# First norm of a fused token-mixing, attention and feed-forward kernel: VectorE sums the channel blocks ahead of the averaging product, and the value products are reordered

### Which function is being tuned?

```python
def _layernorm(x, axis=-1, eps=1e-05):
    m = jnp.mean(x, axis=axis, keepdims=True)
    v = jnp.var(x, axis=axis, keepdims=True)
    return (x - m) / jnp.sqrt(v + eps)

# S4D: K = 2 Re(sum_n Cc * exp(dtA * l)), l = 0..1023
h = _L0_tok_ref(log_dt, x, B, inv_A_real, A_imag, 1024)
h = h + _L0_attn_ref(_layernorm(h), w_qkv, b_qkv, w_out, b_out)
h = h + _L0_ffn_ref(_layernorm(h), gate_w, base_w, base_b, lora_A, lora_B)
# attention: qkv = einsum('bsd,od->bso', x, w_qkv) + b_qkv
```

### Which lines change?

VectorE adds the 8 channel blocks of h, and later of the squares, into a 128x128 tile (`gather`), and TensorE averages with one product in place of eight. For chunks 4 and 5 GpSimd leaves its two products apart, and TensorE accumulates both in PSUM. The padding products are fewer. VectorE's low part of weight unit 2 is cut into four pieces among the steps of the norm. ScalarE's copies, casts, squares and roots, and TensorE's value projections, take another order. VA.1's first 8 products stand ahead of the last 8 of VB.0.

```diff
...
+UNSUMMED = (4, 5)
...
             for r, (G, E) in enumerate(((G1, E1), (G2, E2))):
                 ins = ptt(out=w[:, r, :, :, :], in0=spread(G[:, :, chunk(k)].rearrange("p c s -> p s c"), 3, NA),
                           in1=spread(E[:, :, chunk(k)].rearrange("p a s -> p s a"), 2, CB), op=ALU.mult)
-            link(ins)
-            ins = ptt(out=w[:, 0, :, :, :], in0=w[:, 0, :, :, :], in1=w[:, 1, :, :, :], op=ALU.add)
+            if k not in UNSUMMED:
+                link(ins)
+                ins = ptt(out=w[:, 0, :, :, :], in0=w[:, 0, :, :, :], in1=w[:, 1, :, :, :], op=ALU.add)
             ins.then_inc(parts, 1)
         for u_early in (0, 1, 3):
             weight_low_pool(nc, pool, M, S, u_early)
...
+        def gather(source, h, n):
+
+            nc.vector.tensor_reduce(out=M.gathered[:, n, :].rearrange("p (c s) -> p c s", c=CB),
+                                    in_=half_of(source, h).rearrange("p d c s -> p c s d"), axis=AX.X, op=ALU.add).then_inc(gathered, 1)
+
+        def gather_tokens(h):
+            dve.wait_ge(freed, NCH if h else NCH // 2)
+            gather(M.H, h, 2 * h)
+
+        def gather_squares(h):
+            dve.wait_ge(squared, h + 1)
+            gather(M.sq, h, 2 * h + 1)
+
         def mean_off(h):
             dve.wait_ge(averaged, h + 1)
             tt(half_of(M.cen, h), half_of(M.H, h),
@@ -569,15 +595,22 @@
         multiply(5)
         wrap(6)
         wrap(7)
+        gather_tokens(0)
         mean_off(0)
         multiply(6)
+        gather_squares(0)
         multiply(7)
         scale(0)
         dve.wait_ge(filled, NCH)
         low_part(0)
+        gather_tokens(1)
         mean_off(1)
-        weight_low_dve(nc, dve, M, S, 2)
+        weight_low_piece(nc, dve, M, S, 2, 0)
+        weight_low_piece(nc, dve, M, S, 2, 1)
+        gather_squares(1)
+        weight_low_piece(nc, dve, M, S, 2, 2)
         scale(1)
+        weight_low_piece(nc, dve, M, S, 2, 3)
         low_part(1)
 
     @block.scalar
@@ -660,20 +693,20 @@
         leave(0, 2)
         rounds(6)
         sines(5)
+        rounds(7)
         leave(2, 2)
-        rounds(7)
         sines(6)
         sines(7)
         nc.scalar.activation(M.spare[:, :], M.phase[:, 0:1], ACT.Sqrt)
         square(0)
+        weight_high(nc, act, M, S, 1)
+        root(0)
         leave(4, 2)
-        root(0)
-        weight_high(nc, act, M, S, 1)
         leave(6, 1)
         leave(7, 1)
         weight_high(nc, act, M, S, 2)
+        square(1)
         weight_high(nc, act, M, S, 3)
-        square(1)
         weight_high(nc, act, M, S, 4)
         weight_high(nc, act, M, S, 5)
         root(1)
@@ -693,11 +726,9 @@
                                        channels(E1, h)[:, q * NA // 2:(q + 1) * NA // 2, :], start=True, stop=True)
             ins.then_inc(swapped, 1)
 
-        def average(source, h, into, done):
-            for d in range(DK):
-                ins = nc.tensor.matmul(into[h], M.mean_w[:, :], source[:, d, :, h * HS:(h + 1) * HS],
-                                       start=(d == 0), stop=(d == DK - 1))
-            ins.then_inc(done, 1)
+        def average(n, into, done):
+            pe.wait_ge(gathered, n + 1)
+            nc.tensor.matmul(into[n // 2], M.mean_w[:, :], M.gathered[:, n, :], start=True, stop=True).then_inc(done, 1)
 
         def free_bank(k):
 
@@ -719,10 +750,12 @@
             for q in range(SC // 2):
 
 
-                for e in range(2):
-                    both = W[k % NW][:, 0, 2 * q + e, :, :].rearrange("p c a -> p (c a)")
-                    ins = nc.tensor.matmul(out_at(k)[e * NB:(e + 1) * NB, q, :, :], V[k % NV][:, :, 2 * q + e], spread(both, 1, 2),
-                                           start=True, stop=True, tile_position=(0, e * NB))
+                last = 1 if k in UNSUMMED else 0
+                for part in range(last + 1):
+                    for e in range(2):
+                        both = W[k % NW][:, part, 2 * q + e, :, :].rearrange("p c a -> p (c a)")
+                        ins = nc.tensor.matmul(out_at(k)[e * NB:(e + 1) * NB, q, :, :], V[k % NV][:, :, 2 * q + e], spread(both, 1, 2),
+                                               start=(part == 0), stop=(part == last), tile_position=(0, e * NB))
             ins.then_inc(filled, 1)
 
         for n in range(WARM_UP):
@@ -735,30 +768,23 @@
         short_products(0, 2)
         products(0)
         swap_halves(1)
-        for k in range(1, 5):
-            if k == 4:
-                short_products(4, 3)
+        for k in range(1, 4):
             products(k)
-        short_products(5, 5)
-        pe.wait_ge(freed, 4)
+        products(4)
+        short_products(5, 3)
         pe.wait_ge(summed, NCH)
-        average(M.H, 0, mean_at, averaged)
+        average(0, mean_at, averaged)
         products(5)
-        short_products(6, 4)
-        pe.wait_ge(squared, 1)
-        average(M.sq, 0, var_at, varied)
-        short_products(6, 3)
+        average(1, var_at, varied)
         products(6)
-        short_products(7, 4)
         products(7)
+        pe.wait_ge(freed, 6)
 
         def last_average():
-            pe.wait_ge(freed, NCH)
-            average(M.H, 1, mean_at, averaged)
+            average(2, mean_at, averaged)
 
         def last_variance():
-            pe.wait_ge(squared, 2)
-            average(M.sq, 1, var_at, varied)
+            average(3, var_at, varied)
 
         def turn_h():
 
@@ -1108,17 +1134,18 @@
             nc.tensor.transpose(banks[:, Z_BANK[c], 0:P], z[:, c, :], M.ident[:, :]).then_inc(z_filled, 1)
 
 
-        project("VA.0", 0, DK)
+        project("VA.0", 0, 2 * DK)
         M.last_average()
-        project("VA.0", DK, DK + DK // 2)
-        project("VB.0", 0, DK)
-        project("VA.0", DK + DK // 2, 2 * DK + DK // 2)
+        project("VA.0", 2 * DK, 2 * DK + DK // 2)
+        project("VB.0", 0, DK + DK // 2)
         M.last_variance()
-        project("VB.0", DK, 2 * DK)
+        project("VB.0", DK + DK // 2, 2 * DK)
         project("VA.0", 2 * DK + DK // 2, ALL3)
         M.turn_h()
+        project("VA.1", 0, DK)
         project("VB.0", 2 * DK, ALL3)
-        for name in ACC[2:6]:
+        project("VA.1", DK, ALL3)
+        for name in ACC[3:6]:
             project(name, 0, ALL3)
         project("K1", 0, HALF3)
         pe.wait_ge(M.h_turned, 2 * CB)
```

More of the change, by code:

```diff
@@ L117, in __init__ @@
         self.first = R("ln_first_reciprocal", [P, 2, P])
+        self.gathered = R("ln_gathered", [P, 4, P])
         self.spare, self.magic = R("spare", [P, 1]), R("round_and_quarter", [P, 2])
@@ L185, in weight_low_dve, with weight_low_piece @@
     nc.vector.tensor_tensor(M.low[k][:, :], M.raw[k][:, :], M.high[k][:, :].bitcast(F32), ALU.subtract).then_inc(S.w_low_d, 1)
+def weight_low_piece(nc, dve, M, S, u, n):
+    k, piece = slot_of(u), slice(n * POOL_PIECE, (n + 1) * POOL_PIECE)
+    dve.wait_ge(S.w_high, u + 1)
+    ins = nc.vector.tensor_tensor(M.low[k][:, piece], M.raw[k][:, piece], M.high[k][:, piece].bitcast(F32), ALU.subtract)
+    if n == UNIT // POOL_PIECE - 1:
+        ins.then_inc(S.w_low_d, 1)
 def wait_unit(pe, S, u):
@@ L255, in s4d_and_norm @@
     averaged, centred, squared, varied = sem("ln_averaged"), sem("ln_centred"), sem("ln_squared"), sem("ln_varied")
+    gathered = sem("ln_gathering")
     rooted, newton, scaled = sem("ln_rooted"), sem("ln_newton"), sem("ln_scaled")
```

### What does the profiler show before the change?

How to read it: one execution, slowest core, us unless ns; L and a number is a source line. 1 busy time by engine, 2 the same in 40 slices (tenths; PEclk the granted TensorE clock), 3 DMA queues, 4 the chain that set the end, 5 groups by cost and what they waited for, 6 DMA issues and landing times.

```text
span 208.8 us, 4180 instructions; the slowest of 8 cores (208.1 to 208.8 us)
## 1 busy us (share of the span) xinstructions
PE 187.6 (90%) x1497; PEld 160.1 (77%) x1497; DVE 133.1 (64%) x401; ACT 140.9 (67%) x343; POOL 148.2 (71%) x127
## 2 busy tenths in 40 slices
PE   0096099999999999999999999999999999999994
PEld 0041056899988889998999998998877788888894
DVE  3999989967577790144446687787864464862511
ACT  6999989999789452646888599599779318530000
POOL 4000899999999999994759979998997954940000
PEclk9999859999999999999999999999999999999999
DMA  6980500000396055900699922911990023000112
GB/s 141 286 287 8 198 3 0 3 3 2 111 292 203 0 171 148 286 3 3 201 270 303 330 110 71 294 42 20 286 285 26 0 66 138 2 0 0 64 40 100
DMA packets 4628, 25.02 MB, mean 120 GB/s; under 512 B 640, under 2 KB 1024, under 8 KB 2048
## 3 DMA queue, kind: packets, MB, share of 16 engines
q1 hardware_dynamic: 4608, 24.76, 38.8%
HBM read 23.71 MB, written 1.05 MB: 119 GB/s over the span
## 4 chain that ended last, share of the span: by engine, by line
PE 80%; DVE 16%; issue 1%; DMA 1%; ACT 0%; DVEq 0%; ACTq 0%
PE banks L980 33%; PE banks L1044 11%; PE banks L1084 11%; PE banks L724 5%; PE banks L698 3%; PE banks L1008 3%; PE banks L999 3%; PE banks L711 2%; PE banks L1026 2%; PE banks L1065 2%; DVE banks L460 2%; PE banks L1016 1%; PE banks L1101 1%; DVE s_v L513 1%; DMA s_pack<-pack 1%
## 5 line engine op out<-in xcount | busy, mean ns | idle before, releaser
L178 POOL TENSOR_TENSOR w_low<-w_raw,w_high 128x512 fp32r<-128x512 f32 x72 | 97.4, 1391 | 12.8 <-ACT w_high L163 12.8
L163 ACT CAST w_high<-w_raw 128x2048 fp32r<-128x2048 f32 x20 | 37.7, 1899 | 0.0
L378 POOL TENSOR_TENSOR s_w<-s_g,s_e 128x512 f32<-128x512 f32 x16 | 22.1, 1403 | 18.2 <-DVE s_g L505 18.2
L980 PE MATMUL banks<-x_high,w_low 128*128 128x256 f32 x128 | 33.0, 294 | 0.0
L980 PE MATMUL banks<-x_high,w_high 128*128 128x256 f32 x128 | 31.4, 282 | 0.0
L1193 ACT ACTIVATE at_scores<-at_scores,at_minima 128x128 f32<-128x128 f32 x64 | 24.8, 389 | 5.9 <-DVE at_minima L1296 5.9
L980 PEld LDWEIGHTS banks<-x_high,w_low 128*128 128x128 f32 x128 | 24.3, 190 | 1.4 <-issue 1.2
L687 PE MATMUL banks<-mean_w 128*128 128x512 f32 x14 | 10.2, 891 | 16.1 <-DVE s_r L429 10.5
L980 PEld LDWEIGHTS banks<-x_high,w_high 128*128 128x128 f32 x128 | 24.4, 191 | 0.1
L687 PEld LDWEIGHTS banks<-mean_w 128*128 128x128 f32 x14 | 3.8, 288 | 20.9 <-issue 20.9
L980 PE MATMUL banks<-x_low,w_high 128*128 128x256 f32 x128 | 17.9, 283 | 0.0
(11 more groups left out here) (208 smaller groups left out, 424.1 us busy)
## 6 DMA issues: line engine op xcount, KB each, us to landing
w_raw<-weights SPq DMA_DIRECT2D x20, 1024.0 KB, 7.9
out<-ff_result SPq DMA_DIRECT2D x3, 256.0 KB, 3.1
ff_lora_a_gate<-la_gate SPq DMA_DIRECT2D x1, 544.0 KB, 7.6
at_out_b<-out_b SPq DMA_DIRECT2D x1, 512.0 KB, 3.2
ff_base_b<-base_b SPq DMA_DIRECT2D x1, 512.0 KB, 5.9
ff_lora_b<-lora_bt SPq DMA_DIRECT2D x1, 512.0 KB, 8.7
s_pack<-pack SPq DMA_DIRECT2D x1, 448.0 KB, 4.3
out<-ff_result SPq DMA_DIRECT2D x2, 128.0 KB, 1.8
```

What stands on the lines that cost most here:

```text
L163: nc.scalar.copy(M.high[k][:, :], M.raw[k][:, :]).then_inc(S.w_high, 1)
L178: ins = nc.gpsimd.tensor_tensor(out=M.low[k][:, piece], in0=M.raw[k][:, piece], in1=M.high[k][:, piece].bitcast(F32), op=ALU.subtract)
L378: ins = ptt(out=w[:, r, :, :, :], in0=spread(G[:, :, chunk(k)].rearrange("p c s -> p s c"), 3, NA), in1=spread(E[:, :, chunk(k)].rearrange ...
L980: ins = nc.tensor.matmul(*operands, start=(m == 0), stop=(m == ALL3 - 1))
```

### What were the times without the change?

| | before |
|---|---|
| median of 3 timed runs | 210.56 us |
| profiled execution | 210.5 us |
| its span on the profiled (slowest) core | 208.8 us |
| PE busy | 187.6 us (90%) |
| DVE, ACT, POOL busy | 133.1, 140.9, 148.2 us |
| chain that ended last, PE's share | 80% |
| GpSimd's W products and sums, mean of one at L378 | 1.403 us |
| granted clock of the profiled core | 0.984 |

### What did the forecast say?

The norm of the second half, behind three casts on ScalarE, was taken as the bound: of 5 us taken from TensorE 0.9 is left, less 0.3 for Q0's low weights, 0.6 us, giving 210.0 us, range 208.7 to 212.0.

### Faster or slower?

Slower: a run takes 1.4% more time than it did.

| | before | after |
|---|---|---|
| median of 4 timed runs | 210.45 us | 213.28 us |
| ratio, 95% interval | | 1.0136 (1.0124 to 1.0149) |
| span of the profiled core | 208.8 us | 211.4 us |
| PE busy in the span | 187.6 us | 183.5 us |
| PE's share of the chain that ended last | 80% | 64% |

One of the four runs of the kernel before took 229.95 us, and the ratio is taken without it.

A forecast was written before the change was run, and what follows sets the result against it.

The forecast's parts named there:

- what limits the gain is the norm, not TensorE's work: Second half's norm: x_high ready at 72.1 against 73.0 us, so 0.9 of 5 us gained is left.
- the sum on VectorE: VectorE's two sums over channel blocks: estimated 1.2 us each, as another 128x1024 pass took 1.22.
- the end of the S4D products: The value products on TensorE: expected to end some 2 us earlier, held by VectorE's two sums.
- the square of the second half: ScalarE: copies, sum, mean and square end near 63.0 us, with three casts of 1.85 each before the root.
- the forecast's gain: Whole kernel: 0.9 us left of 5, less 0.3 for Q0's low weights, so 0.6 us faster.
- x_high was taken for the last thing TensorE waits for: TensorE's projections: stands some 3.6 us from about 68.5 for the normed second half, ready at 72.1, then runs as before.
- the 32 projection products behind x_high: TensorE after the normed second half: the same 32 products remain as before at 73.02 us.
- the low weights of Q0: VectorE finishes Q0's low weights later, which costs 0.3 us of the gain.
- no wait was seen for the moved cast itself: TensorE's projections: works until about 68.5 us; its only stall given there is for the normed second half.
- The way to a slower kernel that was named: Clock falling to 0.50 in TensorE's stall, or sums twice as long: 212.5 us; slower by over 2%, chance 0.05.

### Why was the prediction wrong?

The forecast was 210.0 us, slightly faster (208.7 to 212.0); measured were 213.28 us against 210.45 before, ratio 1.0136 (1.0124 to 1.0149).

**The main cause.** The norm of the second half of the tokens became longer than the work TensorE could put in front of it. Its low part x_low ended at 79.09 us instead of 74.82, TensorE waited for it, and the query projection Q0 began 2.8 us later on every core. From the first projection product to Q0 it took 25.4 us where it had taken 21.9. What made the norm late is above all one placement. The cast of weight unit 3 was moved behind the square, so that three casts of 1.8 us, not two, stand between square and root, while ScalarE had stood 2.5 us idle just ahead of the square. With that cast put back alone the kernel took 212.0 us, and this stretch 23.1 to 23.2 us on the three cores whose clock held in it. With it put back and TensorE kept busy with padding products the kernel took 210.9 us, a ratio of 1.0027 (1.0016 to 1.0039) to the kernel before. A second placement costs only while x_low is late: a 1.61 us piece of VectorE's low part of weight unit 2 was put between x_high and x_low, after 3.17 us in which VectorE had waited for the root. With that piece moved ahead into the wait, alone, the kernel took 212.18 us. With the cast back TensorE no longer waited for x_low, and the piece, left where it was, showed no cost.

**Right: what limits the gain is the norm, not TensorE's work.** The forecast said that of 5 us taken from TensorE only 0.9 would be left, since the normed second half is the limit and three casts stand ahead of its root. TensorE's busy time did fall by 4.1 us (187.6 to 183.5), and it waited instead: 2.6 us for VectorE's sums, 2.4 for the cast, 1.0 for x_low. But nothing was left of the gain, by the next three points.

**Mis-sized: the sum on VectorE and the end of the S4D products.** The forecast took 1.2 us for a sum, from another pass over 1024 elements. It took 1.91 to 2.04 us each time. The forecast also had the S4D products (it calls them value products) end 2 us earlier; the first projection product, right behind them, began at 57.45 instead of 58.19, 0.7 us earlier. Together these make the square of the second half end at 65.13 where the forecast had 63.0, and x_high at 74.06 where it had 72.1: some 0.75 us are the sum that stands ahead of this square, and some 1.3 the S4D products (an estimate from these starts and ends). TensorE stood 1.2 and 0.7 us for the two sums of the first half among those products, so their length is the likely reason there too, but no run shows it apart from the doubled products. By x_high at that time alone, with 7.3 us for the 32 products behind it, Q0 would have begun near 81.4, 1.3 us later than in the kernel before: the forecast's gain was lost on this term. That TensorE's sum of eight products would have been better for the second half is not so. With it back there the kernel took 214.69 us, and on the three cores whose clock held Q0 began at 82.56 to 82.99, no earlier than in the changed kernel.

**Wrong: x_high was taken for the last thing TensorE waits for.** The forecast let the 32 projection products behind x_high (the high part of the normed second half) run as before. It left out that 16 of them (the second and third parts of the value projection VA.1) also stand behind x_low. Behind x_high VectorE had a 1.61 us piece, 1.22 us and an x_low of 2.33 us: 5.0 us, where it had been 2.7. Q0 began at 82.9 and not near 81.4. The forecast charged 0.3 us for the low weights of Q0 and nothing for this.

**Wrong: no wait was seen for the moved cast itself.** The second half of the first products of VB.0 reads the high part of unit 3. TensorE stood 2.4 us for it from 64.6 us on, while the forecast had it at work there.

**The way to a slower kernel that was named holds in part.** The forecast's 212.5 us rested on the granted clock falling in the stall, or on sums of twice the length. The sums were 1.6 times as long, and their part is told above. The clock did fall, to 0.50 for some 3.5 us on six of eight cores. But on the two cores where it stayed at 1.00 in this stretch Q0 began no earlier (82.57 and 82.76, against 82.35 to 82.90), and with padding products that kept it at 1.00 on all cores the kernel took 213.11 us. The slow stretch lay in the shadow of the casts. It costs as soon as TensorE is what the rest waits for. With the cast back and no padding, the span was 208.4 us on the core whose clock held throughout and 209.6 to 210.7 where it fell in the wait for the variance. From the first projection product to Q0 that is 23.1 against 24.2 to 24.5 us. The Trainium skill, TensorE: Matmul & The Clock Gate, section "Part 1: The HAM clock gate", has the clock at either 1.2 or 2.4 GHz by how busy the array has lately been. The trace agrees on the two levels, 0.50 and 1.00, and the clock fell during or shortly behind TensorE's waits of 1.2 and 2.4 us. With waits of the same length it fell on six cores and held on two.

**What stays open.** The last 0.6 us (210.9 against 210.3) fits TensorE's 2.2 us of waits for the sums, and Q0 at 80.20 to 80.78 instead of 79.55 to 80.13, but no run took the sums of the first half or the doubled S4D products back alone. The change also took away padding products among the S4D products. In the kernel before the clock stayed at 1.00 between 42 and 58 us on all cores; in the changed kernel it fell there on four of them, and on five in the kernel with the cast back and padding behind the S4D products. In that last kernel the five had spans of 208.7 to 209.4 us and the three others 208.8 to 209.1, so this seems to account for little. The cast and the piece act on one chain, so their single gains, 1.3 and 1.1 us, need not add; they were not moved together.

### What carries over to other kernels?

When work is taken from an engine that is busy all the time, list each of its next inputs with the time it would be ready, the low part and the weights too, and not only the first one; the spare time of each (here 1.7 us) is what may be lost before it shows. In a program of fixed order, work that nobody waits for yet belongs into the waits: the cast into the 2.5 us ahead of the square, the piece into the 3.2 us ahead of the root. And a fallen clock is a cause only where its engine is the one waited for: compare cores that kept it with cores that did not, over the same stretch, before anything is padded.

### What did the runs show of the hardware?

A sum over 8 blocks that lie 1,024 bytes apart, 1024 elements to 128, took VectorE 1.91 to 2.04 us, a pass over 1024 elements with a PSUM operand 1.22 us. The Trainium skill, SBUF — State Buffer, section "Door 1: The DMA port swizzle", has a line of 16 bytes in SBUF, and a cost for each access that crosses to a new one. It would fit a sum whose every element lies on another line; no run here read the same sum in another order.

VectorE's subtraction of two SBUF tiles can slow down beside GpSimd's: two pieces of 128x512 took 1.29 us with GpSimd at rest and 3.33 us beside its low parts, 0.65 against 1.66 us each. The loss varies: one piece took 0.68 us just as GpSimd began, and x_low (128x1024) took 1.57 us beside it in the kernel before, 2.33 in the changed one, and 1.23 once GpSimd's low parts had ended. The sum did not: 1.93 us with GpSimd at rest, 1.98 us beside it. The Trainium skill, SBUF — State Buffer, section "Who interferes with whom", says that a VectorE instruction with two SBUF inputs contends with a GpSimd instruction that reads SBUF, and that a reduce never does; the trace agrees with both. So putting the cast back, which lets GpSimd start at 63.9 instead of 67.0 us, lengthened two of VectorE's pieces by 2 us, ahead of the sum of the squares. It also let GpSimd end at 75.7 instead of 78.0 us, and x_low took 1.23 us.
